# DLRM tower with a complex-valued attention block: encoder phases reordered, other PSUM banks for the products with x, the last tile's turns one product later, VectorE's drain written out

### What does this kernel compute?

```python
# x: 1024 x 2048, four embedding rows of 4 numbers per sample give `strength`
def enc(W1, b1, g, be, W2, b2):                       # twice: er_* and ei_*
    h = gelu(_ln(x @ W1.T + b1, g, be), approximate=False)      # 2048 -> 2048
    return (h @ W2.T + b2).reshape(Bsz, 4, 512)                 # 2048 -> 2048
sr, si = enc(er...), enc(ei...)
q, k, v (real and imaginary) = heads(s @ W.T + b)     # 8 heads of 64, over 4 rows n
ar = qr.kr + qi.ki ; ai = qi.kr - qr.ki
w = softmax(sqrt(ar**2 + ai**2 + 1e-8) / 8)
attn_r, attn_i = (w vr) @ Wo_r.T + bo_r, (w vi) @ Wo_i.T + bo_i
R = attn_r int_Wr[n] - attn_i int_Wi[n] ; I = attn_r int_Wi[n] + attn_i int_Wr[n]
f = cos(phase difference of rows i and j) * strength[i, j]
sup_r, sup_i = sum_ij f R_j, sum_ij f I_j, normalised
mr, mi = complex product of sup with meas_M ; amp = sqrt(mr**2 + mi**2)
z = gelu(_ln(amp @ post_W.T + post_b, post_g, post_be))
h = relu(concat([z, x]) @ W_top1 + b_top1)            # W_top1: 512 rows for z, 2048 for x
h = relu(h @ W_top2 + b_top2) ; y = h @ W_top3
```

### What does the change do?

Five edits, all of order or of banks; the arithmetic is the same.

1. TX for half 0 moves from the third place of `PHASES` to the second, ahead of G1 job 1, and takes `merge=0` with it; G1 job 1 keeps `ln=0`. VectorE's and ScalarE's steps for TX get the merge parts that a spread merge has.
2. TX half 0 writes banks 3, 6, 4 and 5, half 1 writes banks 1, 4, 5 and 7. At the start of TX half 0 PE waits for nothing; half 1 waits for the variance to be read, takes bank 1 last in its first quarter and waits for the evacuation in front of it. The first unit of the G phase behind TX waits for no TX copy, and after half 1 the second unit waits for one.
3. In blend's round 0 each of the turns 0 to 3 moves one product later on PE, and ScalarE's and VectorE's counterparts with it.
4. VectorE's loop ends at round 7, and what is left is written out in another order.
5. `top1` waits for each of its four column blocks instead of for all four.

```diff
 PHASES = [
     dict(kind="G1", job=0),
-    dict(kind="G1", job=1, merge=0, ln=0),
-    dict(kind="TX", half=0),
+    dict(kind="TX", half=0, merge=0),
+    dict(kind="G1", job=1, ln=0),
     dict(kind="G2", job=0, merge=1, load_x=1),
...
-        tx_banks = [bank[0], bank[1], bank[4], bank[5]]
+        tx_banks = [[bank[i] for i in (3, 6, 4, 5)], [bank[i] for i in (1, 4, 5, 7)]]
...
+                        if merge_of is not None and first and e == 1:
+                            std(merge_of)
...
+                        if spread:
+                            merge_lanes(merge_of, [1] if e == 0 else [3])
                         return
...
                     if ph["kind"] == "TX":
-                        if start:
-                            pe.wait_ge(acc_evacuated, ph["acc"])
+                        if start and ph["half"]:
+                            pe.wait_ge(std_ready, 4)
...
-                        if first and a >= 2 and PHASES[PHASES.index(ph) - 1]["kind"] == "TX":
-                            pe.wait_ge(acc_evacuated, a - 3)
+                        prev = PHASES[PHASES.index(ph) - 1]
+                        if first and a >= 2 and prev["kind"] == "TX":
+
+                            pe.wait_ge(acc_evacuated, prev["acc"] + (e if prev["half"] else 0))
...
-                        for j in range(4):
+                        late_bank = ph["kind"] == "TX" and ph["half"] and start and q == 0
+                        for j in (1, 2, 3, 0) if late_bank else range(4):
                             kt = 4 * q + j
+                            if late_bank and j == 0:
+                                pe.wait_ge(acc_evacuated, ph["acc"])
...
             def top1(t):
-                pe.wait_ge(S["z_t_ready"], DT * t + DT)
                 w = tiles(unit(t + 2, "topz"))
-                product_of(bank[5][:, :], lambda kt: x_t[:, kt, :], lambda kt: w[:, kt, :], "topz_done")
+                for kt in range(DT):
+                    pe.wait_ge(S["z_t_ready"], DT * t + kt + 1)
+                    mm = pe.matmul(bank[5][:, :], x_t[:, kt, :], w[:, kt, :], start=kt == 0, stop=kt == DT - 1)
+                mm.then_inc(S["topz_done"], 1)
...
                 if inter:
                     project_out(i, 0, 0)
+                    project_out(i, 0, 1)
                 if i == 0:
                     turn(NT - 1, 0)
-                if inter:
-                    project_out(i, 0, 1)
-                if i == 0:
-                    turn(NT - 1, 1)
```

94 lines of the change are left out of this document (65 added, 29 removed).

### Where does the old version spend its time?

One profiled execution on the slowest core, in us unless ns is written; L12 is line 12 of the kernel. 1 busy time (PEld: TensorE's weight loads), 2 busy tenths in 40 slices (PEclk: granted clock), 3 DMA queues, 4 the chain that ended last, 5 costly groups with the idle time before them and its releaser, 6 DMA issues.

```text
span 2953.3 us, 33154 instructions
## 1 busy us (share of the span) xinstructions
PE 2854.0 (97%) x11792; PEld 2194.7 (74%) x11792; DVE 1823.5 (62%) x2615; ACT 1167.6 (40%) x1796; POOL 102.9 (3%) x65
## 2 busy tenths in 40 slices
...
GB/s 277 379 114 89 96 114 150 174 132 92 107 149 141 97 97 128 138 133 180 293 319 120 86 72 114 93 100 107 100 209 285 248 333 316 319 329 317 319 243 82
DMA packets 170983, 530.85 MB, mean 180 GB/s; under 512 B 12544, under 2 KB 78208, under 8 KB 123904
## 3 DMA queue, kind: packets, MB, share of 16 engines
...
q0 software_dynamic: 1024, 0.07, 0.0%
...
## 4 chain that ended last, share of the span: by engine, by line
PE 86%; DVE 5%; DMA 3%; ACT 3%; issue 1%; SPq 0%; ACTq 0%; DVEq 0%
PE bank L739 45%; PE bank L1685 12%; PE bank L1616 11%; PE bank L1708 6%; PE bank L1632 5%; PE bank L1645 4%; PE bank L1765 2%; DMA w_raw<-w2r 2%; ACT k_st L990 1%; PE bank L1659 1%; DMA w_raw<-w1r 1%; PE bank L1587 1%; DVE w_lo L587 1%; DVE rstd L615 0%; ACT w_hi L448 0%
## 5 line engine op out<-in xcount | busy, mean ns | idle before, releaser
L587 DVE TENSOR_TENSOR w_lo<-w_raw,w_hi 128x512 fp32r<-128x512 f32 x544 | 369.9, 690 | 731.7 <-ACT w_hi L448 730.6
L448 ACT CAST w_hi<-w_raw 128x512 fp32r<-128x512 f32 x544 | 329.9, 617 | 434.0 <-PE bank L739 203.6
L739 PE MATMUL bank<-x_hi,w_hi 128*128 128x512 f32 x1024 | 403.0, 394 | 15.8 <-DVE w_lo L587 15.6
L739 PE MATMUL bank<-h_hi,w_hi 128*128 128x512 f32 x1024 | 402.6, 393 | 6.5 <-ACT stage L523 3.7
L739 PE MATMUL bank<-x_lo,w_hi 128*128 128x512 f32 x1024 | 400.6, 391 | 0.0
L739 PE MATMUL bank<-x_hi,w_lo 128*128 128x512 f32 x1024 | 400.5, 391 | 0.0
L739 PE MATMUL bank<-h_hi,w_lo 128*128 128x512 f32 x1024 | 399.2, 390 | 0.0
L739 PE MATMUL bank<-h_lo,w_hi 128*128 128x512 f32 x1024 | 399.1, 390 | 0.0
L1616 PE MATMUL bank<-s_in,w_qk 128*128 128x512 f32 x1536 | 368.4, 395 | 0.0
L1685 PE MATMUL bank<-ring_f,a_t 128*128 128x512 f32 x768 | 336.5, 592 | 0.0
L1616 PEld LDWEIGHTS bank<-s_in,w_qk 128*128 128x128 f32 x1536 | 285.8, 188 | 58.4 <-DMA s_in<-s 0.4
...
## 6 DMA issues: line engine op xcount, KB each, us to landing
ring_f<-wf SPq DMA_DIRECT2D x80, 1024.0 KB, 6.7
ring_r<-wmeas SPq DMA_DIRECT2D x48, 1024.0 KB, 5.0
w_raw<-w1i SPq DMA_DIRECT2D x32, 1024.0 KB, 4.8
w_raw<-w2r SPq DMA_DIRECT2D x32, 1024.0 KB, 5.6
s<-stage ACTq DMA_DIRECT2D x128, 256.0 KB, 4.8
w_raw<-w2i SPq DMA_DIRECT2D x32, 1024.0 KB, 5.7
s_in<-s SPq DMA_DIRECT2D x32, 1024.0 KB, 7.6
...
```

Source lines behind the costliest of these rows:

```text
L448: act.copy(w_hi[:, q, :], w_raw[:, slot, q * QC:(q + 1) * QC]).then_inc(wh_ready, 1)
L587: dve.tensor_tensor(w_lo[:, q, :], w_raw[:, slot, q * QC:(q + 1) * QC], w_hi[:, q, :], ALU.subtract).then_inc(wl_ready, 1)
L739: mm = pe.matmul(out, a_, b_, start=(kt == 0 and k == 0), stop=(kt == KT - 1 and k == 2))
```

### How fast was the old version?

| | |
|---|---|
| median of three runs | 2949.56 us (2948.72 to 2954.41) |
| the profiled execution | 2955.07 us |
| its span | 2953.3 us |
| granted TensorE clock, mean over the span | 0.986 |
| PE busy | 2854.0 us, 97% |
| VectorE (DVE) busy | 1823.5 us, 62% |
| ScalarE (ACT) busy | 1167.6 us, 40% |
| GpSimd (POOL) busy | 102.9 us, 3% |
| PE in the chain that ended last | 86% |
| mean DMA rate over the span | 180 GB/s |

### Faster or slower?

Run time went down by 0.83%.

The changed kernel takes 2926.86 us (median of four runs, 2925.75 to 2928.56), the kernel before 2951.3 us in the same comparison (four runs, 2948.72 to 2954.41): a ratio of 0.9917, 95% interval 0.9905 to 0.9929. It is 24.4 us faster by the medians, where 26.2 were forecast, and the time lies 3.5 us above the forecast and within the range. Of the 3.5 us 1.7 are the kernel before, whose median is 2951.3 in this comparison and was 2949.56 in the forecast. The profiled execution has a span of 2925.8 us.

A forecast was written before the change was run, and what follows sets the result against it. PE was taken as the bound, busy 2854.0 of 2953.3 us, so the terms are its stalls and lowered clocks. They sum to 26.2 us off the median 2949.6, giving 2923.4 us, range 2916 to 2935.

The forecast's parts named there:

- Merge: Job 0's merge in G1 job 1: moving it removes PE's stalls and lowered clock, nothing replaces them; 12.3 us gained.
- start of TX half 0: First matmuls of TX half 0: free banks remove the wait for bank 1's evacuation; 1.1 us gained.
- End of TX half 0: Behind TX half 0: PE no longer waits for TX's first copy; 1.4 us gained.
- the quiet landing time of 2.0 us: Stores behind TX half 0 were taken to land in 2.0 us, so ScalarE makes the second unit's `w_hi` in time.
- the first rival: TX half 0 ends as half 1 does: stores late behind a load, 3.9 us stall, 1.7 lowered clock; 2929.0 us, chance 0.10.
- Weight loads of G2 job 0: G2 job 0: no cost taken; its rival had a loop of x reloads and casts delaying loads, 2970 us, chance 0.04.
- TX half 1: Both ends of TX half 1: 3.7 us gained at the start, 1.7 lost to clock behind a longer stall; 2.0 us.
- Blend: Blend, round 0: the later first turn no longer waits for `attend`; 6.8 us less late ring loads, 6.1 us gained.
- The ring: Blend, round 0: ring loads behind SyncE's `store_o` are late next, taking back 0.7 us.
- the second rival: Ring loads don't keep up in blend's round 0, the 6.8 us shrink to about 1; 2928.5 us, chance 0.10.
- Drain: VectorE's drain and last `top1`: 2.7 us less waiting for `post`, 0.5 lost, 1.1 from `top1`; 3.3 us gained.
- The -0.5 for GpSimd: Drain: GpSimd's `pair_zero` slows `sup_sum_low` instead of `tail_y`, making VectorE 0.5 us later.

The follow-up runs named there:

- the experiment: In each bullet, the changed kernel with that bullet's edit undone: merge and TX half 0 2938.58 us, TX half 1 2929.42, blend 2932.0, drain order 2930.68.
- the experiment with GpSimd's queue: The changed kernel with the reload of x in G2 job 0 issued by GpSimd instead of SyncE: 2925.24 us.
- those ten traces: Ten traces with the changed kernel's drain and `top1`: 104.7 to 105.7 us from `squares_sum` to the end of the span.

### Why was the prediction right, and where not?

- **Merge, 12.3 us, and start of TX half 0, 1.1 us**: as forecast. The trace has neither stall, and what came in their place is the 0 that was taken. The clock is not part of what is fixed: in the experiment it didn't fall behind the first of the two stalls, and the stretch was 1.5 us shorter than in the kernel before.
- **End of TX half 0, 1.4 us**: wrong in sign, about -0.7. The step that failed is the quiet landing time of 2.0 us. The first store took about that, the second 6.1; and the wait was not followed by `w_hi` alone, but by `normalize` and a table load that G1 has and G2 has not. It is the first rival in small: its 3.9 us stall and lowered clock came as a stall of 1.67 us without a lowered clock. The Trainium skill's rule (Trainium Kernel Development and Optimization, Key Constraints) that queues share the engines and interleave is borne out by these landings; the rule gives no size.
- **Weight loads of G2 job 0**: taken as 0, and nothing else is shown. The phase took 178.7 and 177.3 us with the old order and 178.0 with the new one (median of eight traces). The four stalls of the profiled execution, which suggest a cost, came to less in the other seven. The rival named the right loop, as the experiment with GpSimd's queue showed (176.3 us), but the loop costs 1.0 and 2.4 us in the two traces with the old order and 1.7 by the median with the new one, and not the whole gain.
- **TX half 1, 2.0 us**: 2.6 by the experiment's medians, 3.1 by its trace, 2.1 by the trace of the kernel before. Both halves of the argument held: nine products, then 1.56 us idle (1.7 forecast) with no lowered clock, and the removed wait worth nothing. The stall behind it is 4.71 us (5.7 forecast), as stores landed sooner; the lowered clock behind it cost 2.6 us (1.7 forecast).
- **Blend, 6.1 us**: 5.1 by the experiment's medians, 4.2 by its trace, 5.4 by the trace of the kernel before; the last two differ by 1.1 us, for the clock stayed low for longer before. The third projection came 12.0 us behind the first, as forecast. Missing in the term is a turn: two stood in front of that projection before and one stands there now, so 0.4 us were only moved. The ring took 1.0 us, not 0.7. The argument against the second rival, that a 1 MB load takes under 3 us at the rate of that stretch, was misread: at 306 GB/s (kernel before, 2231 to 2247 us) it is 3.4 us, as long as a product, and the landing times in the changed kernel grow from 6.8 to 14.7 us there.
- **Drain, 3.3 us**: the order 3.1 by the experiment's trace and 3.8 by its medians, `top1` 0.8 instead of 1.1, together 3.9 to 4.6; 5.0 by the trace of the kernel before. The -0.5 for GpSimd held nearly: three VectorE instructions were lengthened by 5.7 us in all before and by 4.7 now, but VectorE stands idle for 1.23 us that it didn't before, and `tail_x1` is done 0.4 us later. What was too small is the gain at `post`: the wait is 0.75 us (0.63 to 1.20 in those ten traces), where 1.4 was forecast.

The misses went both ways: -2.1 at the end of TX half 0, -0.7 to -1.9 in blend, +0.6 to +1.7 in the drain, +0.1 to +1.1 at TX half 1. That they cancel to within 2 us of the forecast gain is luck. Where the stalls stand, and for all but the end of TX half 0 what comes in their place, was read rightly from the rows. Nor are the 24.4 us better known than to 2 or 3 us: one lowered clock more or less is 1.6 us, and the profiled execution of the changed kernel was lucky by that in blend and unlucky by 2.5 in G2 job 0.
